# Moving a bias addition and two units of neighbour sums in a two-layer graph attention kernel

## The chip, the cores and the metric

The kernel runs on one core of a Trainium2 chip. The metric is the device time of one launch in microseconds. Five engines work side by side: TensorE (PE, with its weight loads shown as PEld), VectorE (DVE), ScalarE (ACT), GpSimd (POOL) and SyncE (SP, which here only issues DMAs). The kernel is written by hand: each engine has one list of instructions which it runs in order, and semaphores are the only thing that orders the engines among each other.

## What is computed

Two graph layers over 2048 nodes with 512 features, each followed by a residual addition and a layer norm. The first is an attention over a dense 2048x2048 mask with 8 heads and then an MLP of four layers. The second scores 10000 edges, forms a softmax per node over the edges and all other allowed neighbours (whose score is zero), and multiplies the result with the node rows.

```python
# layer 1
h = jax.nn.elu(att @ Wh)                      # 8 heads
out = relu(enc @ W1.T + b1); out = relu(out @ W2.T + b2); out = relu(out @ W3.T + b3)
x = layernorm(x + (out @ W4.T + b4))
# layer 2
att = (q[sub] * k[obj]).sum(-1) / sqrt(64)     # per edge and head
scores[:, sub, obj] = att; scores = where(mask, -inf, scores); scores[:, i, i] = 1e-7
x = layernorm(x + (softmax(scores).sum(heads) / 8) @ x)
```

## The kernel before, in words

**Order of the stages.** First the loads, the transposes and the edge sort's first step, then the long attention loop (PE L735 and L750, fed by DVE L1386 and L1401), then the MLP (PE L758, L770, L782, L790), the q and k projections (PE L799 and L807), the gather stage, the statistics of the softmax, and the last pass (PE L942 and L955) with the second layer norm.

**The last MLP layer.** The node rows x lie in SBUF as `xs`, 16 tiles of 128 rows by 512. SP reloads them in two halves of 2 MB: the first at L481, the second at L483 once `sort_step` has reached 3, which is when DVE has written the slots of the sort (L1455). DVE then adds the bias row `b4_row` to a half in one instruction over 128x4096 elements (L1474). For each tile t, PE multiplies into one of two PSUM banks (L790, four passes of about 0.43 us; it waits on `y_ready` until tile t-2 has been taken out of that bank), DVE adds PSUM and `xs` (L1478), and takes the statistics (L1480). After the eighth tile of a half come eight small aggregations (L1487). Before the change the addition for tiles 8 to 15 stands between tile 7 and tile 8. After tile 12 DVE also inverts the first half's deviations and normalises tiles 0 and 1 (L1467, L1460), from which the projections start.

**The projections and the gather stage.** PE works through 16 tiles (L807) and their results go to DRAM. When all of q, k and x1 have landed, POOL begins to gather rows of k and q for 94 tiles of edges with indirect DMAs (L586, L593), rings of 5 and 3 buffers deep. DVE multiplies and reduces them (L1556, L1558), ACT takes exponentials (L1211), and PE adds them up by node (`guard_sums`, L849).

**The neighbour sums.** Beside this, PE needs 64 units of work that depend on nothing in the gather stage: `neighbour_sums(step)` multiplies the adjacency with three parts of x1, 12 matmuls (L830) per unit. `sums(n)` issues the next n units. They are dealt out by hand: 2 ahead, 4 in each of the 12 chunks of the gather stage (`FILL`), 1 at its end, and then single units after certain chunks of the two following passes: those in `FILL_LIMITS` in the pass over L912, which spreads the per-node limit to the edges, and those in `FILL_SEGMENTS` in the pass over L927, which sums the edge weights by node. Unit 51 (the fourth of the last group) releases the first of four reloads of x1 (`parts_free`, L514), and unit 63, the last, lets POOL go on with its last gather (L602, L611) and ACT copy the sums out (L1197).

**Between the gather stage and the second pass.** After the last `guard_sums`, DVE adds a constant (L1594), ACT takes a logarithm, DVE scales and rounds (L1596 to L1598). PE clears PSUM bank 4 (L902) after the first of these and begins L912 after the last. In the pass over L912, chunks 0 to 7 release DVE's subtraction, ACT's exponential and DVE's splitting into parts (L1601 to L1609, `p_ready`), for which the pass over L927 waits; chunks 8 to 11 release the second half of that.

Of the kernel before, what the change touches and what calls it, by code (L numbers as in the profile page):

```python
# [54 lines left out]
def build(nc, a):  # L55
    ds = bass.ds
    with ExitStack() as ctx:
# [306 lines left out]
                   + [(s, 16) for s in qk_dma + x1_dma])  # L364
        CHUNKS = SP_ // CH
        FILL = (1, 1, 1, 1)
        FILL_LIMITS, FILL_SEGMENTS = (0, 2, 4, 6, 8, 10), (0, 1, 3, 4, 6, 7, 9)
        Q_POS = (1, 3, 5, 7)
        Q_TILES = [c * CH + p for c in range(1, CHUNKS) for p in Q_POS if c * CH + p < ST]
        Q_ROWS = [t for t in range(ST) if t not in Q_TILES]  # L370
# [11 lines left out]
        def _(sp):  # L382
# [113 lines left out]
            for n, t in enumerate(Q_TILES):  # L496
                if n == 0 or t // CH != Q_TILES[n - 1] // CH:
                    c = t // CH
                    _, ks = nc.values_load_multi_w_load_instructions(
                        k_off[0:1, c * CH:(c + 1) * CH], engines=[mybir.EngineType.SP], min_val=0, max_val=KW * (NT - 1),  # L500
                        skip_runtime_bounds_check_because="the table is clamped to the last node tile")
                if n >= 2:
                    sp.wait_ge(q_spread, n - 1)
                sp.dma_start(q_node[n % 2], q_dram[ds(ks[t % CH] * (P // KW), P), :]).then_inc(node_in[n % 2], 16)
# [111 lines left out]
        def _(pe):  # L616
# [220 lines left out]
            def node_tiles(c):  # L837

                _, vals = nc.values_load_multi_w_load_instructions(
                    k_off[0:1, c * CH:(c + 1) * CH], engines=[mybir.EngineType.PE], min_val=0, max_val=KW * (NT - 1),  # L840
                    skip_runtime_bounds_check_because="the table is clamped to the last node tile")
                return vals

            def guard_sums(c):
                pe.wait_ge(sort_step, 4)
                pe.wait_ge(e1_ready, c + 1)
                ks = node_tiles(c)
                for k in range(min(CH, ST - c * CH)):
                    last = mm(ps[:, 4, ds(ks[k], H)], Ob[:, c * CH + k, :], e1b[:, c * CH + k, :], start=False, stop=False,  # L849
                              skip_group_check=True)  # L850
                last.then_inc(e1_ps, 1)
# [29 lines left out]
            step = 2  # L881
            def sums(n):
                for s in range(step, min(step + n, NB * NT)):
                    neighbour_sums(s)
                return min(step + n, NB * NT)

            one_hot_transposed(0)
            for c in range(CHUNKS):
                spreads = [n for n, t in enumerate(Q_TILES) if t // CH == c]
                for place, units in enumerate(FILL):  # L890
                    step = sums(units)
# [5 lines left out]
                    guard_sums(c - 1)  # L897
            step = sums(1)
            guard_sums(CHUNKS - 1)

            pe.wait_ge(stat_dve, 1)
            mm(ps[:, 4, :], zero[:, :], zero[:, :].unsqueeze(1).broadcast_to([P, 4, P]), start=True, stop=False, skip_group_check=True)  # L902
# [3 lines left out]
            for c in range(CHUNKS):  # L906
# [9 lines left out]
                if c in FILL_LIMITS:  # L916
                    step = sums(1)

            for c in range(CHUNKS):
# [9 lines left out]
                if c in FILL_SEGMENTS:  # L929
                    step = sums(1)  # L930
# [314 lines left out]
        def _(dve):  # L1245
# [3 lines left out]
            def own_step(ins):  # L1249

                own[0] += 1
                ins.then_inc(dve_own, 1)
                dve.wait_ge(dve_own, own[0])
# [203 lines left out]
            def normalised(t, u, slot_turn):  # L1457
                dve.wait_ge(hi_done, t + 1)
                dve.wait_ge(x1_dma[u], slot_turn * 16 + 16)
                v.tensor_scalar(y[u], xs[:, ds(t, 1), :].rearrange("p o n -> p (o n)"),  # L1460
                                var[:, ds(t, 1), 0:1].rearrange("p o n -> p (o n)"),
                                rstd[:, ds(t, 1)], ALU.subtract, ALU.mult).then_inc(x1_ready, 1)

            def inverted(n):
                part = slice(n % 2 * NT // 2, (n % 2 + 1) * NT // 2)
                dve.wait_ge(dev_ready, n + 1)
                v.reciprocal(rstd[:, part], rstd[:, part]).then_inc(rstd_ready, 1)  # L1467
                dve.wait_ge(rstd_ready, n + 1)

            dve.wait_ge(b4_in_s, 16)  # L1470
            for half, landed in enumerate((x_res_in, x_late_in)):
                part = slice(half * NT // 2, (half + 1) * NT // 2)
                dve.wait_ge(landed, 16)
                own_step(v.tensor_tensor(xs[:, part, :], xs[:, part, :],  # L1474
                                         b4_row[:, :].unsqueeze(1).broadcast_to([P, NT // 2, F]), ALU.add))
                for t in range(half * NT // 2, (half + 1) * NT // 2):
                    dve.wait_ge(z4_ps, t + 1)
                    v.tensor_tensor(xs[:, t, :], ps[:, 6 + t % 2, :], xs[:, t, :], ALU.add).then_inc(y_ready, 1)  # L1478
                    dve.wait_ge(y_ready, t + 1)
                    v.bn_stats(stats[:, t, :], xs[:, t, :]).then_inc(st_ready, 1)  # L1480
                    if t == NT - 4:
                        inverted(0)
                        for u in range(2):
                            normalised(u, u, 0)
                dve.wait_ge(st_ready, (half + 1) * NT // 2)
                for t in range(half * NT // 2, (half + 1) * NT // 2):
                    v.bn_aggr(var[:, t, :], stats[:, t, :]).then_inc(var_ready, 1)  # L1487
# [173 lines left out]
            def places(c):  # L1661

                _, offs = nc.values_load_multi_w_load_instructions(
                    r_off[0:1, c * CH:(c + 1) * CH], engines=[mybir.EngineType.DVE], min_val=0, max_val=r_place(NT - 1),
                    skip_runtime_bounds_check_because="the table is clamped to the last node tile")
                return offs
# [63 lines left out]
```

## Time and profile before

| What | Value |
|---|---|
| median of 3 runs | 1160.47 us (1157.04 to 1164.07) |
| the profiled execution | 1162.41 us, its span 1160.7 us |
| PE busy | 1074.5 us, 93% of the span |
| DVE busy | 850.1 us, 73% |
| POOL busy | 632.1 us, 54% |
| ACT busy | 323.8 us, 28% |
| mean granted PE clock | 0.963 of 2.4 GHz |

The span is counted from the first to the last instruction; all times in the rows below are microseconds from its start. In a timeline the number in brackets is how long the engine had been idle before the instruction, and what ended that. The chain of work that ended last is followed back from the last instruction, at each step to what released it.

### The profile page before, as it was taken

Reading aid. Unit: us, or ns where it says so; the run is one execution under the profiler, and the core shown is the slowest. Engines: PE = TensorE matmul, PEld = TensorE weight load, DVE = VectorE, ACT = ScalarE, POOL = GpSimd, SP = SyncE. Lnnn points to the kernel's source line nnn. Section 1 sums busy time; section 2 is a strip of 40 time slices with the busy share of each in tenths; the row PEclk is TensorE's granted clock in tenths of the full one; section 3 lists DMA queues with packets and bytes.
Section 4 is the critical chain, followed back from the end, with each engine's and each line's share of the span. In section 5 each row is a group of like instructions: output and inputs, shape, how many; then the busy total and the mean of one; then the engine's idle time right before and its main releaser. Section 6 shows DMA issues by size and latency. Waiting matters only on the chain.

```text
span 1160.7 us, 13177 instructions
## 1 busy us (share of the span) xinstructions
PE 1074.5 (93%) x3655; PEld 504.9 (43%) x3679; DVE 850.1 (73%) x1473; ACT 323.8 (28%) x513; POOL 632.1 (54%) x581
## 2 busy tenths in 40 slices
PE   6998999999999999999998999987999998959990
PEld 3554454444444444444443444433444443534440
DVE  3844798989999999999757655567777774167776
ACT  1366651120011102000169233330210112043442
POOL 1045677787788888200037772027777777067750
PEclk9998999999999999999999999998999998968995
DMA  8655432111111111001130133237888887357753
GB/s 251 255 206 182 126 101 64 28 29 28 28 32 33 28 28 28 28 28 28 44 120 2 65 110 114 108 109 220 261 254 272 265 263 211 132 185 205 208 164 145
DMA packets 73932, 144.72 MB, mean 125 GB/s; under 512 B 27054, under 2 KB 28283, under 8 KB 71323
## 3 DMA queue, kind: packets, MB, share of 16 engines
q1 hardware_dynamic: 43898, 79.98, 20.5%
q0 software_dynamic: 29408, 63.08, 18.5%
q10 hardware_dynamic: 576, 1.05, 0.3%
q8 instruction: 25, 0.41, 0.1%
q14 instruction: 25, 0.20, 0.0%
HBM read 126.73 MB, written 17.33 MB: 124 GB/s over the span
## 4 chain that ended last, share of the span: by engine, by line
PE 75%; POOL 10%; DVE 7%; issue 4%; DMA 2%; ACT 1%; SPq 0%; DVEq 0%; ACTq 0%; POOLq 0%
PE ps L750 28%; PE ps L807 9%; PE ps L735 8%; PE ps L955 7%; POOL arena L586 6%; PE ps L643 5%; PE ps L830 4%; POOL arena L593 4%; PE ps L758 2%; PE ps L790 2%; PE ps L655 1%; PE ps L681 1%; PE ps L942 1%; DMA arena<-q_dram,srt 1%; DVE arena L1386 1%
## 5 line engine op out<-in xcount | busy, mean ns | idle before, releaser
L750 PE MATMUL ps<-arena 128*128 128x512 f32 x768 | 329.8, 592 | 0.0
L1401 DVE SCALAR_TENSOR_TENSOR arena<-arena,q_col,adjT 128x512 f32<-128x512 f32 x384 | 279.3, 748 | 26.4 <-PE ps L750 3.2
L750 PEld LDWEIGHTS ps<-arena 128*128 128x128 f32 x768 | 145.9, 190 | 183.7 <-issue 117.6
L571 POOL DMA_INDIRECT s_dram<-pay,addr x80 | 86.4, 1080 | 148.0 <-DVE addr L1455 123.9
L556 POOL DMA_INDIRECT t_dram<-eid,tidx x80 | 97.9, 1224 | 117.3 <-DVE tidx L1295 59.4
L830 PE MATMUL ps<-U,adjT 128*128 128x512 bf16 x492 | 152.0, 388 | 5.1 <-ACT adjT L1197 3.6
L586 POOL DMA_INDIRECT arena<-k_dram,srt x94 | 94.9, 1010 | 88.4 <-DMA k_dram<-arena 60.1
L735 PE MATMUL ps<-arena 128*128 128x512 f32 x256 | 115.3, 605 | 2.9 <-DVE arena L1386 2.9
L564 POOL DMA_INDIRECT t_got<-t_dram,tidx x80 | 104.3, 1304 | 24.4 <-issue 24.4
L807 PE MATMUL ps<-WT,arena 128*128 128x512 f32 x256 | 112.6, 593 | 1.6 <-ACT arena L1144 1.6
L559 POOL DMA_INDIRECT ef<-in_adj,fn_i x80 | 98.4, 1229 | 25.8 <-issue 25.8
L1386 DVE SCALAR_TENSOR_TENSOR arena<-arena,q_col,adjT 128x512 f32<-128x512 f32 x128 | 92.9, 748 | 12.8 <-PE ps L735 7.0
L830 PE MATMUL ps<-arena,adjT 128*128 128x512 bf16 x252 | 97.6, 387 | 0.1
L1677 DVE TENSOR_TENSOR adjT<-ps,adjT 128x512 f32 x94 | 65.0, 692 | 22.9 <-DVE adjT L1677 12.4
L830 PEld LDWEIGHTS ps<-U,adjT 128*128 128x128 fp8e4 x512 | 48.5, 99 | 66.2 <-issue 17.3
L735 PEld LDWEIGHTS ps<-arena 128*128 128x128 f32 x256 | 48.2, 193 | 63.1 <-issue 46.9
L807 PEld LDWEIGHTS ps<-WT,arena 128*128 128x128 f32 x256 | 47.4, 190 | 55.4 <-issue 55.4
L1064 ACT ACTIVATE den<-arena 128x512 f32 (+1 forms) x16 | 10.1, 631 | 218.5 <-DVE arena L1357 218.5
L611 POOL DMA_INDIRECT arena<-x_dram,srt x44 | 42.0, 954 | 49.0 <-PE ps L830 34.8
L593 POOL DMA_INDIRECT arena<-q_dram,srt x51 | 55.8, 1094 | 20.5 <-issue 11.6
L1558 DVE TENSOR_REDUCE WT<-adjT 128x8 f32<-128x512 f32 x94 | 64.5, 686 | 3.2
L643 PE MATMUL ps<-arena 128*128 128x512 f32 x128 | 60.9, 622 | 4.8 <-DMA arena<-in_W 4.8
(293 smaller groups left out, 1292.5 us busy)
## 6 DMA issues: line engine op xcount, KB each, us to landing
arena<-in_adj SPq DMA_DIRECT2D x16, 1024.0 KB, 5.1
arena<-q_dram SPq DMA_DIRECT2D x43, 256.0 KB, 3.8
arena<-r_dram SPq DMA_DIRECT2D x30, 256.0 KB, 3.2
adjT<-f_dram SPq DMA_DIRECT2D x4, 1280.0 KB, 10.5
den<-rden_dram SPq DMA_DIRECT2D x32, 128.0 KB, 2.9
U<-in_x SPq DMA_DIRECT2D x2, 2048.0 KB, 9.2
x_dram<-arena SPq DMA_DIRECT2D x16, 256.0 KB, 2.1
q_dram<-arena SPq DMA_DIRECT2D x16, 256.0 KB, 2.0
```

The lines of the kernel that those rows point to most:

```text
L556: nc.gpsimd.indirect_dma_start(out=t_dram, out_offset=bass.IndirectOffsetOnAxis(ap=tidx[:, t:t + 1], axis=0), in_=eid[:, t:t + 1], in_offs ...
L559: nc.gpsimd.indirect_dma_start(out=adj_got[:, t:t + 1], out_offset=None, in_=adj_flat, in_offset=bass.IndirectOffsetOnAxis(ap=fn_i[:, t:t ...
L564: nc.gpsimd.indirect_dma_start(out=t_got[:, t:t + 1], out_offset=None, in_=t_dram, in_offset=bass.IndirectOffsetOnAxis(ap=tidx[:, t:t + 1] ...
L586: nc.gpsimd.indirect_dma_start(out=k_rows[t % KR], out_offset=None, in_=k_dram, in_offset=bass.IndirectOffsetOnAxis(ap=srt[:, t, 1:2], axi ...
L593: nc.gpsimd.indirect_dma_start(out=q_rows[g % QR], out_offset=None, in_=q_dram, in_offset=bass.IndirectOffsetOnAxis(ap=srt[:, t, 0:1], axi ...
L643: last = mm(ps[:, 4 + i % 2, :], xT[i % 2][:, k * P:(k + 1) * P], W_in[:, k, :], start=(k == 0), stop=(k == KT - 1))
L735: mm(ps[:, 2 * (m % 2) + u, :], Us[u][:, j, :], Pw[j % NP_BUF], start=(j == 0), stop=(j == NT - 1)).then_inc(P_free, 1)
L750: mm(ps[:, 2 * v + u, :], Us[u][:, j, :], Pw[j % NP_BUF], start=(j == 0), stop=(j == NT - 1)).then_inc(P_free, 1)
L807: last = mm(ps[:, 4 + w, :], x1T[u][:, k * P:(k + 1) * P], wT[k], start=(k == 0), stop=(k == KT - 1))
L830: last = mm(ps[:, i, :], adj8[:, j, (4 * g + i) * P:(4 * g + i + 1) * P], rhs, start=(j == 0 and part == 0), stop=(j == NT - 1 and part == 2))
L1386: v.scalar_tensor_tensor(out=Pw[j % NP_BUF], in0=r_b[u], scalar=q_col[:, j, u:u + 1], in1=adjT[:, j, m * BLK:(m + 1) * BLK], op0=ALU.max, ...
L1401: v.scalar_tensor_tensor(out=Pw[j % NP_BUF], in0=r_b[u], scalar=q_col[:, j, ds(hp * 2 + u, 1)], in1=adjT[:, j, ds(b * BLK, BLK)], op0=ALU.max,
```

## The change

The program of DVE issues both bias additions of L1474 first, the second one as soon as the second half of x has landed, and only then the loop over the tiles; the eight aggregations stay where they are. The program of PE issues two further units directly behind the last `guard_sums`, ahead of the wait for DVE and of L902. The lists of the two passes become shorter by one unit each and their places shift by one chunk; the number of units stays 64.

```diff
-        FILL_LIMITS, FILL_SEGMENTS = (0, 2, 4, 6, 8, 10), (0, 1, 3, 4, 6, 7, 9)
+        FILL_LIMITS, FILL_SEGMENTS = (1, 3, 5, 7, 9), (0, 2, 4, 6, 8, 10)
...
             step = sums(1)
             guard_sums(CHUNKS - 1)
+            step = sums(2)

             pe.wait_ge(stat_dve, 1)
...
                 own_step(v.tensor_tensor(xs[:, part, :], xs[:, part, :],
                                          b4_row[:, :].unsqueeze(1).broadcast_to([P, NT // 2, F]), ALU.add))
+            for half in range(2):
                 for t in range(half * NT // 2, (half + 1) * NT // 2):
                     dve.wait_ge(z4_ps, t + 1)
                     v.tensor_tensor(xs[:, t, :], ps[:, 6 + t % 2, :], xs[:, t, :], ALU.add).then_inc(y_ready, 1)
```

## Rows read from the trace of the kernel before

**Rows 1.** The page: the chain that ended last, and one group of instructions
```profile
PE 75%; POOL 10%; DVE 7%; issue 4%; DMA 2%; ACT 1%; SPq 0%; DVEq 0%; ACTq 0%; POOLq 0%
...
L1677 DVE TENSOR_TENSOR adjT<-ps,adjT 128x512 f32 x94 | 65.0, 692 | 22.9 <-DVE adjT L1677 12.4
```

**Rows 2.** Timeline of DVE, last MLP layer: start, duration, instruction, idle before
```profile
595.01 4.42 DVE L1474 TENSOR_TENSOR U<-U,b_row 128x4096 f32<-128x4096 f32 x1
613.51 0.69 DVE L1478 TENSOR_TENSOR U<-ps,U 128x512 f32<-128x512 f32 x1 [14.08 <-PE ps L790]
...
626.91 0.64 DVE L1487 BATCH_NORM_AGGREGATE var<-stats 128x2 f32<-128x6 f32 x8
627.47 4.39 DVE L1474 TENSOR_TENSOR U<-U,b_row 128x4096 f32<-128x4096 f32 x1
...
636.07 0.69 DVE L1478 TENSOR_TENSOR U<-ps,U 128x512 f32<-128x512 f32 x1 [1.43 <-PE ps L790]
...
639.50 0.69 DVE L1478 TENSOR_TENSOR U<-ps,U 128x512 f32<-128x512 f32 x1 [0.30 <-PE ps L790]
...
642.21 0.68 DVE L1478 TENSOR_TENSOR U<-ps,U 128x512 f32<-128x512 f32 x1
```

**Rows 3.** Timeline of PE in the same stage
```profile
611.52 17.33 PE L790 MATMUL ps<-WT,arena 128*128 128x512 f32 x40
632.64 12.29 PE L790 MATMUL ps<-WT,arena 128*128 128x512 f32 x24 [3.79 <-DVE U L1478]
```

**Rows 4.** The one line L483, second half of x: start, time to landing
```profile
L483 SPq DMA_DIRECT2D U<-in_x x1: 390/390/390, 595.1 to 595.1; - x1
...
DMA to landing us min/median/max: 9.2/9.2/9.2
```

**Rows 5.** Timeline of POOL: scatter, first gather, first gather of the last pass
```profile
628.68 4.02 POOL L571 DMA_INDIRECT s_dram<-pay,addr  x1 [0.30 <-issue]
...
768.48 1.00 POOL L586 DMA_INDIRECT arena<-k_dram,srt  x1 [60.06 <-DMA k_dram<-arena]
...
1021.92 0.95 POOL L611 DMA_INDIRECT arena<-x_dram,srt  x1 [34.76 <-PE ps L830]
```

**Rows 6.** Stretches: length, busy of PE, PEld, DVE, ACT, POOL; clock, DMA, GB/s
```profile
784.00:968.00 184.00, 168.08 (x764) 77.02 (x778) 136.71 (x213) 25.48 (x44) 142.12 (x138) 0.98 0.81 256
...
979.00:981.00 2.00, 1.86 (x5) 0.75 (x5) 0.00 (x0) 0.00 (x0) 1.56 (x2) 0.50 0.75 176
```

**Rows 7.** The chain in order of time: one unit before and one after the gap
```profile
968.24 2.59 PE ps L830 x12
...
979.14 4.78 PE ps L830 x11
```

**Rows 8.** Timeline of PE from the end of the gather stage on
```profile
973.97 0.83 PE L849 MATMUL ps<-WT,arena 128*128 128x8 bf16 x6 [0.35 <-issue]
975.18 1.12 PE L902 MATMUL ps<-zero 128*128 128x512 f32 x2 [0.38 <-DVE WT L1594]
977.19 0.43 PE L912 MATMUL ps<-WT,adjT 128*128 x3 [0.88 <-DVE WT L1598]
...
983.75 0.55 PE L912 MATMUL ps<-WT,adjT 128*128 x16
...
986.75 0.86 PE L912 MATMUL ps<-WT,adjT 128*128 x16
...
1000.42 0.62 PE L927 MATMUL ps<-WT,arena 128*128 128x25 bf16 x8
...
1021.48 0.65 PE L927 MATMUL ps<-WT,arena 128*128 128x25 bf16 x14
```

**Rows 9.** Timeline of DVE in the same stretch
```profile
976.17 0.23 DVE L1598 CAST WT<-WT 128x128 f32<-128x128 bf16 x1
993.81 0.69 DVE L1601 TENSOR_TENSOR WT<-WT,ps 128x512 f32<-128x512 f32 x1 [17.41 <-PE ps L912]
...
996.86 0.69 DVE L1609 TENSOR_TENSOR WT<-WT 128x512 bf16<-128x512 f32 x1
```

## The prediction

> **What bounds the kernel now.** I read the chain that ended last first, because the change moves work and adds none. PE carries 75% of it, POOL 10% and DVE 7% [rows 1]; so an edit counts only where PE, or in the gather stage POOL, stands still. Then I read the timelines of DVE and PE around the two places that are edited, and last the waits of whoever comes behind them, to see whether time won there reaches the end.
>
> In the last MLP layer PE sets the pace until tile 7. The second bias addition then holds DVE from 627.47 for 4.39 us [rows 2]. PE has only two banks ahead of it, so it stops for 3.79 us and goes on at 632.64 [rows 3]; tile 10 reaches DVE late even then, 1.43 us after DVE was free for it [rows 2]. Between the gather stage and the second pass PE waits twice for DVE (0.38 and 0.88 us) and stands for the loading of its registers between (0.35 us before and more inside the first chunk of L912) [rows 8], and the granted clock falls to 0.50, the 1.2 GHz level, so that the unit behind the gap takes 4.78 us [rows 6, 7] where one takes 2.59 us at the full clock [rows 7].
>
> **Part one: the second bias addition.** Removed from between tiles 7 and 8: 4.39 us of DVE. It goes behind the first one, which ends at 595.01 + 4.42 = 599.43 [rows 2]. There it must wait for the second half of x, which is issued at 595.1 and takes 9.2 us [rows 4], so it starts at about 604.4 and ends at 608.8. DVE's next work, tile 0, starts at 613.51 after 14.08 us of idleness, released by PE [rows 2]. The cover is therefore 613.5 - 608.8 = 4.7 us, and the addition costs nothing there. Queued behind that new wait on DVE are the tiles and nothing else; SP issues nothing in between, and ACT waits for DVE only in the statistics of tile 7.
>
> What DVE does after tile 7: the eight aggregations start at 626.91 and end where the addition now starts, 627.47 [rows 2]. Tile 8 thus starts at 627.5 and no longer at 631.9 (627.47 + 4.39). From there on the pace is PE's again. Tile 0 reaches DVE at 613.51, and the first stretch of PE's work, 40 passes of 0.43 us, gives 1.72 us a tile [rows 2, 3]. So tile 12 comes at 613.51 + 12 x 1.715 = 634.1; before, it came at 639.50 [rows 2]. That is 5.4 us: 4.39 of the addition, and 1.0 that PE lost in addition, because it restarted at half clock. After tile 12 the order is the same as before (one inversion and two normalisations, then tile 13, which before started at 642.21 [rows 2]), so I carry 5.4 us on. ACT must have the first deviations by then; it takes them right behind the aggregations, so they stand ready some 5 us ahead.
>
> Does this lead arrive? The projections are a chain of PE work that begins with the normalised tile 0. POOL's first gather waits for the last of k and had then been idle for 60.06 us [rows 5]: the sort was long finished, so nothing on POOL holds the lead back. One thing there looks dangerous and is not: a scatter of POOL took 4.02 us while the bias addition ran [rows 5]. The moved addition will hold another scatter in the same way, but 60.06 us of idleness absorb it. The gather stage itself depends on its own rings and on POOL's issue rate, of which POOL is busy 142.12 us of 184 [rows 6]; it should slide forward whole. I take 5.4 us; the bounds are 4.4 us (only the addition itself) and 5.5 us.
>
> **Part two: two units in the gap.** Before, PE's work from the end of the last `guard_sums` (973.97 + 0.83 = 974.8) to the end of the first unit behind it (983.75) took 8.95 us [rows 8]. In it are L902, one chunk of L912, one unit, and idleness. After the change PE runs two units first: 974.8 + 2 x 2.59 = 980.0. DVE finishes L1598 at 976.17 + 0.23 = 976.4 [rows 9], long before, so the waits no longer stop PE, and the register loads stand behind 24 queued matmuls. L902 is two passes of the form of L790's, of which 40 took 17.33 us [rows 3], so 0.87 us for two: L912 begins at about 980.9.
>
> From 983.75 to the end of the pass over L927, 1021.48 + 0.65 = 1022.1, there are 38.4 us [rows 8], with 12 units, chunks 1 to 11 of L912 and all of L927. After the change the same stretch has 11 units and chunks 0 to 11: 38.4 - 2.59 + 0.45 (8 of the small matmuls, of which 16 take 0.86 [rows 8]) = 36.3 us. It ends at 980.9 + 36.3 = 1017.2 instead of 1022.1. That is 4.9 us. The units now lie between pairs of chunks everywhere, and I take off 0.4 us for small matmuls that hid behind units less well: 4.5 us. In other words about 2.3 us of idleness and 2.2 us of slow clock. The lower bound is 2.3 us, if the clock falls anyway; the upper 5.2.
>
> What is late next in that stretch? The pass over L927 waits for the first parts. They are released by chunk 7 of L912; DVE began on them at 993.81 and ended at 996.86 + 0.69 = 997.55, and L927 began at 1000.42, so there are 2.9 us of slack [rows 8, 9]. The change keeps two units and four chunks between chunk 7 and L927, so the slack stays. The first reload of x1 is released by unit 51, which now ends near 977.4 instead of 983.8; the transfer lands beside POOL's gathers, and nobody waits for it until much later. The last unit gives POOL the sign to go on at 1021.92 [rows 5]. It used to have 14 small matmuls behind it and now has 6, so this release gains about 0.3 us less than the end of the pass, 4.2 us. The last pass takes 94 additions on DVE of 692 ns each, whose idleness is mostly a wait for the one before [rows 1]; so DVE paces it and not POOL, and its start, which hangs on the end of the pass over L927 through a chain on DVE, moves forward with that. So the 4.5 us should reach the end.
>
> On the clock I weigh one rule. The row shows the clock at 0.50 after PE had been mostly idle for 3 us, and eleven matmuls at the low level [rows 6, 7]. The Trainium skill, page "TensorE: Matmul & The Clock Gate", section "What's actually happening", says that the number of slow matmuls at a restart differs between runs, 6, 11 or 14 in one kernel. By the row the clock's share is 2.2 us; as an estimate from that page it would be between 1.2 and 2.8 us, at 0.2 us each, and the whole gain between 8.9 and 10.5 us.
>
> **Sum.** 5.4 + 4.5 = 9.9 us. The profiled execution took 1162.4 us for a span of 1160.7 (1.7 us lie around it), which gives 1152.5 us. It lies 1.9 us above the median of the three runs, 1160.5; from that the result is 1150.6, and I say 1151.
>
> **Rivals.**
> First, the clock falls all the same (the two units only delay the idleness, or PE's queue still stops on the register loads). For it: those loads show as idleness before L849 even with a unit ahead [rows 8]. Against it: DVE is done 3.6 us before the two units end. Gain 5.4 + 2.3 = 7.7 us, 1153 us.
> Second, the lead of part one is lost in the gather stage. POOL, DMA and PE all run near their limits there (142, 0.81 and 168 of 184 us) [rows 6], and a shift might make the rings stop differently. Against it: every start in that stage hangs on one event, the landing of k. Gain 4.5 us, 1156 us.
> Third, on the other side: the second half of x lands late. All tiles now wait for it, where before eight of them did not. Below 613.5 - 4.4 = 609.1 it costs nothing; beyond, each microsecond delays tile 0, and once the transfer takes 9.2 + 4.7 + 5.4 = 19.3 us part one is a loss; a loss of the whole change needs 23.8 us. At 32 us it would be 1169. The row says 9.2 us with nothing but small scatters beside it [rows 4], so this is unlikely.
> Fourth, the change does not do what it says: the gap's idleness belongs to something behind the units and part one is absorbed as well; about 1160 us.
>
> **How the numbers follow.** Forecast 0.70; first rival 0.13; second 0.09; third 0.03; fourth 0.05. The forecast's own range is 1147 to 1155: bounds of the parts (6.7 to 10.7 us) and a median that is itself known only to about 2 us, from runs 7 us apart. To leave out no more than 2 in 10 the range needs the second rival: 1146 to 1157. A measurement of this kernel can tell about 0.5%, 5.8 us, from no change, that is below 1154.7. The forecast lies beyond that in nine of ten cases, the first rival in most, the second not: faster 0.79, same 0.17, slower 0.04.
>
> **What would show it.** In the changed trace the two additions of L1474 start near 595 and 604.4, DVE's idleness before tile 0 falls to about 5 us, L790 runs without a stop at tile 10, and the first gather of POOL starts near 763.1. In the gap, two full-clock units stand between L849 and L902, L912 starts without a wait, the clock stays at 1.00, and the pass over L927 ends near 1012.2 (5.4 and 4.5 us earlier, so by 9.9 in all). The prediction is wrong if POOL starts early but the gather stage ends where it did, if the clock falls again in the second pass, or if L927 waits for `p_ready`.

## The result, and the profile after

The changed kernel takes 1153.31 us (median of 5 runs, 1151.33 to 1154.42) against 1160.59 us before (5 runs, 1157.04 to 1164.07). The ratio is 0.9934 with a 95% interval from 0.991 to 0.9959: 7.3 us faster by the medians, where 9.9 us were forecast: inside the forecast's range, but nearer to the first rival's 7.7 us and 1153 us than to its point. Its profiled execution took 1153.77 us for a span of 1151.9 us.

The timeline of DVE in the last MLP layer of the changed kernel (start, duration, instruction, idle before) answers to [rows 2]. The added lines move L1474 to L1475 and L1478 to L1480:

```profile
595.38 4.42 DVE L1475 TENSOR_TENSOR U<-U,b_row 128x4096 f32<-128x4096 f32 x1
604.79 4.46 DVE L1475 TENSOR_TENSOR U<-U,b_row 128x4096 f32<-128x4096 f32 x1 [4.99 <-DMA U<-in_x]
613.82 0.69 DVE L1480 TENSOR_TENSOR U<-ps,U 128x512 f32<-128x512 f32 x1 [4.58 <-PE ps L790]
...
627.22 0.64 DVE L1489 BATCH_NORM_AGGREGATE var<-stats 128x2 f32<-128x6 f32 x8
627.78 0.66 DVE L1480 TENSOR_TENSOR U<-ps,U 128x512 f32<-128x512 f32 x1
...
634.35 0.69 DVE L1480 TENSOR_TENSOR U<-ps,U 128x512 f32<-128x512 f32 x1 [0.30 <-PE ps L790]
```

Part one does what was expected: the addition waits for the transfer, ends 4.58 us before it is needed, and tile 8 follows directly on the aggregations. The timeline of PE, first of the changed kernel and then of the kernel before, shows what comes of it:

```profile
611.83 27.81 PE L790 MATMUL ps<-WT,arena 128*128 128x512 f32 x64
640.43 0.66 PE L799 MATMUL ps<-ident,arena 128*128 128x128 f32 x4 [0.79 <-DVE U L1480]
642.72 5.25 PE L807 MATMUL ps<-WT,arena 128*128 128x512 f32 x8 [1.63 <-ACT arena L1145]
```

```profile
645.71 0.66 PE L799 MATMUL ps<-ident,arena 128*128 128x128 f32 x4 [0.78 <-DVE U L1478]
648.00 3.69 PE L807 MATMUL ps<-WT,arena 128*128 128x512 f32 x8 [1.63 <-ACT arena L1144]
```

All 64 passes now run in one piece (before: two pieces, 17.33 and 12.29 us, with 3.79 us between [rows 3]), and the projections begin 5.3 us earlier. But their first eight matmuls took 5.25 us here and 3.69 before. POOL's timeline shows that this time is gone when the gathers begin, 3.75 us earlier and not 5.3 [rows 5]:

```profile
764.73 1.00 POOL L586 DMA_INDIRECT arena<-k_dram,srt  x1 [56.25 <-DMA k_dram<-arena]
```

Between the gather stage and the second pass the timeline of PE answers to [rows 8]:

```profile
967.89 0.80 PE L849 MATMUL ps<-WT,arena 128*128 128x8 bf16 x6 [0.64 <-issue]
...
973.72 1.02 PE L903 MATMUL ps<-zero 128*128 128x512 f32 x2
974.58 0.55 PE L913 MATMUL ps<-WT,adjT 128*128 x16
...
991.80 0.43 PE L928 MATMUL ps<-WT,arena 128*128 128x25 bf16 x3
992.92 0.68 PE L928 MATMUL ps<-WT,arena 128*128 128x25 bf16 x5 [0.68 <-issue]
...
997.73 0.56 PE L928 MATMUL ps<-WT,arena 128*128 128x25 bf16 x16
```

The gap is closed: two units (968.8 to 973.7), L903 and L913 follow without a wait, 5.9 us from the end of `guard_sums` to the start of L913 where 6.1 were forecast. From there on the forecast misses. But inside the first chunk of L928 there is now a wait of 0.68 us that was not there before, and the unit behind it runs from 993.45 to 997.7, 4.3 us. The clock over two stretches (columns as in [rows 6]: PEclk stands behind POOL's count) says why:

```profile
991.00:993.00 2.00, 1.32 (x20) 0.97 (x18) 0.62 (x2) 0.42 (x1) 0.00 (x0) 1.00 0.00 0
...
994.00:997.00 3.00, 3.00 (x9) 1.03 (x7) 0.29 (x1) 0.00 (x0) 0.00 (x0) 0.51 0.00 0
```

It falls to 0.51 behind the new wait. DVE's timeline answers to [rows 9]:

```profile
970.10 0.23 DVE L1600 CAST WT<-WT 128x128 f32<-128x128 bf16 x1
985.24 0.69 DVE L1603 TENSOR_TENSOR WT<-WT,ps 128x512 f32<-128x512 f32 x1 [14.91 <-PE ps L913]
...
988.28 0.70 DVE L1611 TENSOR_TENSOR WT<-WT 128x512 bf16<-128x512 f32 x1
...
1014.59 0.56 DVE L1615 TENSOR_REDUCE WT<-ps 128x128 f32<-128x384 f32 x1 [20.30 <-PE ps L928]
```

The first parts are ready at 988.98, 2.8 us ahead of L928, so DVE is not what PE waits for. The prediction had named one such fall as a sign of being wrong ("if the clock falls again in the second pass"), and expected 1.00 throughout; the clock fell again, one pass later than the gap. The row of before that answers to the last one:

```profile
1022.17 0.56 DVE L1613 TENSOR_REDUCE WT<-ps 128x128 f32<-128x384 f32 x1 [19.18 <-PE ps L927]
```

From the end of the last `guard_sums` (968.69, before 974.80) to the first instruction of DVE behind the pass (1014.59, before 1022.17) it is 45.90 us against 47.37: 1.5 us won, not 4.5.

**The ledger.** I cut each of the 13 profiles of this study at six events. Every number is the difference of two starts or ends in the timelines, in us: *MLP* from tile 0 on DVE to the first transposing matmul of the projections (L799), *proj* from there to POOL's first gather, *gather* to the end of the last `guard_sums`, *pass* to DVE's first instruction behind L927, *rest* to the end of the span. Columns not affected by the edit should agree between kernels, apart from what varies by itself. Two rows do not have the same work in the same columns as the rest. In "unit ahead" a unit that the others with the new lists have in *pass* is in *gather*. In "dry run" one unit runs behind the event that ends *pass*. A unit is 2.59 us, so their *pass* compares with the others as 46.5 and 48.45, and the *gather* of "unit ahead" as 206.3.

| profile | tile 0 at | MLP | proj | gather | pass | rest |
|---|---|---|---|---|---|---|
| before | 613.51 | 32.20 | 122.77 | 206.32 | 47.37 | 138.53 |
| before, again | 612.63 | 33.46 | 122.75 | 207.67 | 47.63 | 138.36 |
| late load, order before | 613.15 | 31.97 | 122.78 | 208.14 | 46.58 | 138.18 |
| idle work in the gap | 612.99 | 33.51 | 124.18 | 206.33 | 45.71 | 137.78 |
| units only | 613.41 | 33.63 | 124.24 | 205.86 | 44.71 | 138.65 |
| bias only | 613.37 | 26.51 | 124.46 | 203.38 | 47.57 | 138.51 |
| changed | 613.82 | 26.61 | 124.30 | 203.96 | 45.90 | 137.31 |
| changed, again | 612.17 | 26.56 | 122.75 | 205.67 | 46.28 | 138.17 |
| evenly dealt | 613.67 | 26.63 | 124.45 | 202.64 | 43.35 | 137.56 |
| evenly dealt, awake | 613.50 | 26.71 | 122.76 | 207.62 | 43.51 | 137.20 |
| dry run | 612.79 | 26.63 | 122.74 | 208.52 | 45.86 | 137.36 |
| unit ahead | 613.05 | 26.69 | 124.25 | 208.90 | 43.91 | 137.60 |
| late load, changed | 619.86 | 28.73 | 122.75 | 209.09 | 44.52 | 137.65 |

The first pair of profiles differs by 8.8 us in span, and 2.4 us of that is the gather stage, which turns out to vary by itself (below).

### The profile page after: what moved, and what is told of

The parts are those of the page before. It is cut to its first block, busy times and chain, and to the rows that moved or that the text cites. A ratio compares the mean times of both kernels' runs of the same rounds, so it can differ in the third digit from the quotient of the medians.

```text
span 1151.9 us, 13177 instructions
## 1 busy us (share of the span) xinstructions
PE 1070.8 (93%) x3655; PEld 505.0 (44%) x3679; DVE 850.6 (74%) x1473; ACT 323.5 (28%) x513; POOL 626.7 (54%) x581
## 3 DMA queue, kind: packets, MB, share of 16 engines
HBM read 126.73 MB, written 17.33 MB: 125 GB/s over the span
## 4 chain that ended last, share of the span: by engine, by line
PE 76%; POOL 9%; DVE 6%; issue 4%; DMA 3%; ACT 1%; SPq 0%; DVEq 0%; ACTq 0%; POOLq 0%
PE ps L750 29%; PE ps L807 10%; PE ps L735 8%; PE ps L956 7%; POOL arena L586 5%; PE ps L643 5%; PE ps L830 5%; POOL arena L593 4%; PE ps L790 2%; PE ps L758 2%; DMA arena<-k_dram,srt 2%; PE ps L655 1%; PE ps L681 1%; PE ps L943 1%; DVE arena L1387 1%
## 5 line engine op out<-in xcount | busy, mean ns | idle before, releaser
L559 POOL DMA_INDIRECT ef<-in_adj,fn_i x80 | 95.3, 1191 | 24.6 <-issue 24.6
L611 POOL DMA_INDIRECT arena<-x_dram,srt x44 | 42.0, 954 | 47.9 <-PE ps L830 33.6
```

Source lines behind the costliest of these rows:

```text
L559: nc.gpsimd.indirect_dma_start(out=adj_got[:, t:t + 1], out_offset=None, in_=adj_flat, in_offset=bass.IndirectOffsetOnAxis(ap=fn_i[:, t:t ...
```

## The experiments

### Each part alone, and the changed kernel again

The first kernel has the new order of the additions and the unit lists of before:

```diff
-        FILL_LIMITS, FILL_SEGMENTS = (1, 3, 5, 7, 9), (0, 2, 4, 6, 8, 10)
+        FILL_LIMITS, FILL_SEGMENTS = (0, 2, 4, 6, 8, 10), (0, 1, 3, 4, 6, 7, 9)
...
             guard_sums(CHUNKS - 1)
-            step = sums(2)
```

> Only the bias addition is moved; the unit lists and the gap are as before. Theory (the parts add up, each where the trace of the changed kernel shows it): tile 12 of the last MLP layer comes 5.4 us earlier, the first projection too; if the clock stays up there the whole 5.3 us arrive, if it falls as in the changed kernel's profile only 3.7. So 4 to 5.5 us faster, ratio 0.995 to 0.9965, and the gap at the second pass looks as before (L912 starts 2.4 us after the last guard_sums, slow unit behind it). Rival (the shift makes the gather stage shorter by itself, 2.4 us in the changed kernel's profile): 7 to 8 us faster, ratio 0.993 to 0.994.

It took 1155.22 us (6 runs) against 1161.12 (17 runs), ratio 0.9943, interval 0.9923 to 0.9963: 6.6 us by the ratio. Its profile (timeline of PE) has the slow start of the projections and the old gap:

```profile
642.17 5.39 PE L807 MATMUL ps<-WT,arena 128*128 128x512 f32 x8 [1.63 <-ACT arena L1144]
...
970.10 0.43 PE L912 MATMUL ps<-WT,adjT 128*128 x3 [0.88 <-DVE WT L1599]
```

The time lies between what the two theories said. The ledger explains it: the MLP stage is 26.5 us, but before it is not 32.2 each time. It is 32.0 to 33.6 in five profiles with the old order, so part one is worth 5.5 to 7.1 us there.

The second kernel is the kernel before with the `sums(2)` and the lists of the change, and nothing else:

```diff
-        FILL_LIMITS, FILL_SEGMENTS = (0, 2, 4, 6, 8, 10), (0, 1, 3, 4, 6, 7, 9)
+        FILL_LIMITS, FILL_SEGMENTS = (1, 3, 5, 7, 9), (0, 2, 4, 6, 8, 10)
...
             guard_sums(CHUNKS - 1)
+            step = sums(2)
```

> Only the units are moved. Theory: the stretch from the last guard_sums to the end of the pass over L927 shrinks by about 1.5 us as in the changed kernel (47.4 to 45.9), not by the 4.5 of the prediction, because three chunks of small matmuls in a row (10, 11 and 0) run PE's queue dry and the clock falls there: a wait of about 0.7 us in the first chunk of L927 and one unit of 4.3 instead of 2.6 us. Total 1 to 2.5 us faster, ratio 0.998 to 0.999. Rival (that dip of the clock was chance of one execution): no wait inside the first chunk of L927 or no slow unit behind it, and 4 to 5 us faster, ratio 0.996.

1159.29 us (12 runs), ratio 0.9981, interval 0.9968 to 0.9995: 2.2 us by the ratio. In the timeline of PE the wait inside the first chunk is there, with no slow unit behind it in this execution, as the next chunk comes 3.2 us later:

```profile
1000.26 0.43 PE L928 MATMUL ps<-WT,arena 128*128 128x25 bf16 x3
1001.28 0.78 PE L928 MATMUL ps<-WT,arena 128*128 128x25 bf16 x5 [0.59 <-issue]
1004.49 0.95 PE L928 MATMUL ps<-WT,arena 128*128 128x25 bf16 x16
```

So the wait came back with the lists, and the fall of the clock behind it does not come every time. The two parts give 0.9943 x 0.9981 = 0.9924 together; they add up within the intervals.

The third is the changed kernel without any edit.

> The changed kernel once more, for a second profile. Theory: the wait inside the first chunk of L927 comes back, because it lies in the program; the slow clock at the first projection (8 matmuls in 5.25 us instead of 3.7) and the length of the gather stage (204 against 206 us) may come out otherwise, because the program there is the same as before. Time 1151 to 1155, ratio 0.993 to 0.995. Rival (all three are properties of the program): all three come back the same.

1154.17 us (6 runs), ratio 0.9933, interval 0.9912 to 0.9954, on the same chip as the two above. Three rows of its timeline of PE, to compare with the first profile:

```profile
641.02 3.69 PE L807 MATMUL ps<-WT,arena 128*128 128x512 f32 x8 [1.63 <-ACT arena L1145]
...
966.32 0.83 PE L849 MATMUL ps<-WT,arena 128*128 128x8 bf16 x6 [1.45 <-ACT WT L1212]
...
992.96 0.68 PE L928 MATMUL ps<-WT,arena 128*128 128x25 bf16 x5 [0.59 <-issue]
```

```profile
969.00:972.00 3.00, 3.00 (x11) 1.17 (x10) 0.00 (x0) 0.71 (x3) 2.35 (x3) 0.70 0.79 203
```

The wait in the first chunk returned (0.59 us), this time at full clock. The slow start of the projections did not: 3.69 us for the same eight matmuls in the same program. The gather stage took 205.67 us instead of 203.96. The theory holds in all three points. The clock fell at another place (second fence, columns as in [rows 6]): PE had waited 1.45 us for ACT ahead of the last `guard_sums`, and the two units in the gap took 6.65 us (967.22 to 973.87) instead of 5.2. So filling the gap does not keep the clock up in every execution. It did in the other six profiles with two units there.

### The units dealt out evenly

```diff
-        FILL_LIMITS, FILL_SEGMENTS = (1, 3, 5, 7, 9), (0, 2, 4, 6, 8, 10)
+        FILL_LIMITS, FILL_SEGMENTS = (1, 3, 5, 7, 9, 11), (1, 3, 5, 7, 9)
```

> The changed kernel, but with the 11 remaining units dealt evenly, one after each pair of chunks of both passes: FILL_LIMITS (1, 3, 5, 7, 9, 11), FILL_SEGMENTS (1, 3, 5, 7, 9). No three chunks stand in a row. Theory (the register loads of three unfilled chunks cause the wait and the clock's fall): no wait in the first chunk of L927, no slow unit, the stretch from the last guard_sums to the end of L927 falls from 45.9 to 42.5 to 43.5 us, and the kernel is 2 to 3 us faster than the changed one, about 10 us faster than before, ratio 0.991. Rival (PE waits there for DVE's p_ready or loses the clock anyway): the stretch stays within 0.7 us of 45.9.

1150.23 us (6 runs), ratio 0.991, interval 0.9888 to 0.9932. Beside the changed kernel on the same chip that is 3.9 us less by the medians, though their intervals overlap, and between their two profiles 3.0 us of the difference lies in the gather stage and 2.9 us in the pass. Between the chunks 10 and 11 of L913 and the first two of L928 there is a unit, and no wait (timeline of PE); the clock over the whole stretch is 1.00 (second fence, columns as in [rows 6]):

```profile
989.73 0.68 PE L913 MATMUL ps<-WT,adjT 128*128 x14
992.85 0.93 PE L928 MATMUL ps<-WT,arena 128*128 128x25 bf16 x16
```

```profile
966.60:1010.70 44.10, 43.56 (x345) 23.64 (x352) 5.89 (x14) 4.23 (x9) 10.47 (x12) 1.00 0.43 144
```

The pass is 43.35 us. The prediction of the change amounts to 47.4 - 4.5 = 42.9 us for this stretch: it described this kernel rather than the one that was made.

### Five chunks in a row

```diff
-        FILL_LIMITS, FILL_SEGMENTS = (1, 3, 5, 7, 9), (0, 2, 4, 6, 8, 10)
+        FILL_LIMITS, FILL_SEGMENTS = (1, 3, 5, 7, 9), (2, 4, 6, 8, 10, 11)
```

> The changed kernel with FILL_SEGMENTS (2, 4, 6, 8, 10, 11) in place of (0, 2, 4, 6, 8, 10): five chunks of small matmuls in a row (10, 11, 0, 1, 2) instead of three, the same number of units. Theory (a chunk without a unit runs PE's queue dry because its register loads take longer than its eight matmuls; the pass over L942, which has no units, shows 0.57 us of waiting per chunk): two more waits of 0.6 us in the first chunks of L927 and a fall of the clock in every profile, the stretch from the last guard_sums to the end of L927 1 to 3 us longer than the 45.9 to 46.3 of the changed kernel; 1 to 3 us slower than it, ratio to before 0.994 to 0.996. Rival (the wait of the changed kernel is for p_ready and not for loads): the stretch stays at 45 to 46.3 us, as p_ready comes no later.

The waits grow in number with the chunks that have no unit beside them (timeline of PE, then one stretch with the clock):

```profile
993.68 0.43 PE L928 MATMUL ps<-WT,arena 128*128 128x25 bf16 x3
994.70 1.07 PE L928 MATMUL ps<-WT,arena 128*128 128x25 bf16 x8 [0.58 <-issue]
996.36 1.09 PE L928 MATMUL ps<-WT,arena 128*128 128x25 bf16 x8 [0.59 <-issue]
998.02 0.70 PE L928 MATMUL ps<-WT,arena 128*128 128x25 bf16 x5 [0.57 <-issue]
```

```profile
997.00:999.00 2.00, 1.43 (x11) 0.93 (x11) 0.00 (x0) 0.00 (x0) 0.00 (x0) 0.50 0.00 0
```

Three waits of 0.57 to 0.59 us, each where a chunk loads the registers of the next, and the clock at half behind them. The bare chunks follow each other at 1.66 us, where two chunks behind two queued units took 0.4 us together (974.58 to 974.98 in the changed kernel): the price of a bare chunk is more than the wait that is seen in it.

The stretch is 45.86 us by the ledger, no more than the 44.5 to 46.3 of the four profiles with the lists of the change, but this does not speak against the theory's size. With these lists the last unit has moved behind the last chunk of small matmuls, and DVE's first instruction, which ends the stretch, no longer waits for it (first PE, then DVE):

```profile
1016.35 0.59 PE L830 MATMUL ps<-U,adjT 128*128 128x512 bf16 x2
```

```profile
1016.54 0.56 DVE L1615 TENSOR_REDUCE WT<-ps 128x128 f32<-128x384 f32 x1 [20.45 <-PE ps L928]
```

That unit runs where PE otherwise idles ahead of L943: the idleness there is 3.76 us instead of 6.45 in the changed kernel. With its 2.59 us the same work took 48.45 us, 2.2 to 2.6 us more than in the two profiles of the changed kernel, as expected (1 to 3). The time was 1154.46 us, ratio 0.994 (0.9922 to 0.9957), as expected but not to be told from the changed kernel. Even pairs with the last unit behind the last chunk were not tried.

### The clock in the gap, by itself

The kernel before, with three matmuls on zeros behind the last `guard_sums`; nothing reads their results:

```diff
             guard_sums(CHUNKS - 1)
+            for _ in range(3):
+                mm(ps[:, 5, 0:4*P], zero[:, :], zero[:, :].unsqueeze(1).broadcast_to([P, 4, P]), start=True, stop=True, skip_group_check=True)
```

> The kernel before, with three matmuls on zeros (2.6 us, results unused) behind the last guard_sums and nothing else changed. They take no unit out of the passes, so they can only keep the clock up in the gap. Theory of the prediction (2.2 us of the gain is clock, 2.3 us idleness filled): the first unit of the second pass takes 2.6 instead of 4.6 us, the stretch from the last guard_sums to the end of L927 falls from 47.4 to 45.2 us, the kernel is 1.5 to 2.5 us faster than before, ratio 0.998. Rival (the clock falls all the same, as zeros do not count or the idleness only moves): the stretch stays at 47 us or grows by the 2.6 us, ratio 1.000 to 1.002.

The timeline of PE in the gap:

```profile
976.18 0.83 PE L849 MATMUL ps<-WT,arena 128*128 128x8 bf16 x6 [1.07 <-ACT WT L1213]
976.87 2.82 PE L901 MATMUL ps<-zero 128*128 128x512 f32 x6
980.39 0.72 PE L914 MATMUL ps<-WT,adjT 128*128 x8
```

The next unit runs from 980.97 at full clock. The stretch is 45.71 us against 47.37, so the clock's share of this gap is 1.7 us by this pair of profiles, where I had put 2.2. By the unit behind the gap it is 1.6 to 2.5 us: 4.19 to 5.07 us in the four profiles with the gap as it was, 2.58 here. The work on zeros took no time of its own that shows: that unit starts 3.96 us behind the end of `guard_sums`, before 4.34. In total 1162.18 us, ratio 0.9991 (0.9975 to 1.0006): a gain of 1.7 us cannot be told from none in the total, only in the trace.

### The clock at the start of the projections

The evenly dealt kernel with one such matmul ahead of the first transposes and one and a half behind them:

```diff
+            mm(ps[:, 0, 0:4*P], zero[:, :], zero[:, :].unsqueeze(1).broadcast_to([P, 4, P]), start=True, stop=True, skip_group_check=True)
             pe.wait_ge(y_ready, NT)
...
             x1_transposed(0, 0)
+            mm(ps[:, 0, 0:4*P], zero[:, :], zero[:, :].unsqueeze(1).broadcast_to([P, 4, P]), start=True, stop=True, skip_group_check=True)
+            mm(ps[:, 0, 0:2*P], zero[:, :], zero[:, :].unsqueeze(1).broadcast_to([P, 2, P]), start=True, stop=True, skip_group_check=True)
```

> The evenly dealt kernel with three clearing matmuls on zeros more, results unused, in the two idle places of PE around the first transposes (0.8 and 1.6 us). They compute nothing that is needed. In four of six profiles so far PE's first eight matmuls of the projections took 5.2 to 5.4 us at half clock, in two 3.7. Theory (the idleness before them is what lets the clock fall): they take 3.7 us here, and the kernel gains up to 1.5 us against the evenly dealt one in executions where the clock fell, 0 to 1.5 in the median; ratio to before 0.989 to 0.991. Rival (zeros do not count as work for the clock, or the fall has another cause): still 5.2 us or more in the profile, and no gain or 0.2 us lost.

The timeline of PE at the start of the projections:

```profile
639.26 1.02 PE L793 MATMUL ps<-zero 128*128 128x512 f32 x2
640.21 0.66 PE L800 MATMUL ps<-ident,arena 128*128 128x128 f32 x4
642.50 3.69 PE L808 MATMUL ps<-WT,arena 128*128 128x512 f32 x8 [0.34 <-ACT arena L1148]
```

3.69 us, as the theory says. One profile is weak evidence, since without this work 6 of the 12 others also show 3.7 us. The total is 1152.14 us, ratio 0.9908 (0.9891 to 0.9925), against 0.991 for the evenly dealt kernel: no gain that could be measured. Whether the zeros prevent the dip each time stays open.

### The cover of the moved addition

In the changed kernel and in the kernel before, the second half of x is loaded 11 to 12 us later (issued at 606.2 and 607.0, before 595.1):

```diff
             sp.wait_ge(sort_step, 3)
+            sp.wait_ge(z3_sb, 2)
             sp.dma_start(xs[:, NT // 2:NT, :], x_view[:, NT // 2:NT, :]).then_inc(x_late_in, 16)
```

> The changed kernel with the load of the second half of x issued only when ACT has stored the second tile of the third MLP layer, about 12 us later (607.3 instead of 595.5). Theory (all tiles wait for the second half, cover 4.6 us): landing at 616.5, addition ends at 621, tile 0 at 621 instead of 613.8, PE stops on its two full banks and comes back at half clock, the first transposes of the projections 7 to 9 us later than in the changed kernel; the kernel takes 1160 to 1162 us, ratio 1.000. Rival (PE's banks and the idleness further on absorb it): below 1157 us.

> The kernel before with the same late load of the second half of x. Theory (the first eight tiles hide it, as the second addition comes at 627.5 and the load lands at 616.5): no change, ratio 0.998 to 1.002. Rival (the load itself disturbs something, for instance POOL's scatter or the SP queue behind it): slower by 1 us or more.

The changed order: 1165.10 us (12 runs), ratio 1.0022, interval 1.0005 to 1.0039, slower than the kernel before. In its timeline of DVE the addition waits for the transfer, and tile 2 for PE, which had stopped on its full banks:

```profile
615.39 4.43 DVE L1476 TENSOR_TENSOR U<-U,b_row 128x4096 f32<-128x4096 f32 x1 [17.07 <-DMA U<-in_x]
...
624.42 0.69 DVE L1481 TENSOR_TENSOR U<-ps,U 128x512 f32<-128x512 f32 x1 [1.83 <-PE ps L791]
```

Tile 0 comes 6.0 us later than in the changed kernel's profile and the first transposes 8.2 us later (648.59 against 640.43). The third rival's working has no term for those other 2.1 us: it counts only the delay of tile 0, and by it a half that lands at 615.4, 20.3 us after the old time of issue, would not yet have made the whole change a loss. The order of before took 1162.10 us with the same late load, ratio 0.9997 (0.9984 to 1.0011), and its second addition starts where it always did (627.11, before 627.47 [rows 2]). So the eight tiles did hide this delay, and the change gives this tolerance up for time. My 1160 to 1162 us for the late changed kernel was too low by 3 us; 209.09 us in its gather stage, the longest of all, may account for that much, which is not shown.

### One unit ahead of the last guard_sums

```diff
-            step = sums(1)
+            step = sums(2)
             guard_sums(CHUNKS - 1)
-            step = sums(2)
+            step = sums(1)
```

> The evenly dealt kernel with two units ahead of the last guard_sums and one behind it, instead of one and two. In five profiles PE waited 0.35 to 1.45 us ahead of that guard_sums, in the longer cases for ACT's exponential. Theory (a unit there fills that wait, and one unit of 2.6 us still covers the 1.6 us that DVE needs afterwards): no wait ahead of the last guard_sums, L912 starts without one, 0 to 1 us faster than the evenly dealt kernel, ratio to before 0.990 to 0.991. Rival (the guard_sums, now up to 2 us later, and L912 behind one unit only, open a new wait of PE for DVE's L1598): the same or up to 1 us slower than the evenly dealt kernel.

The timeline of PE:

```profile
972.60 0.29 PE L849 MATMUL ps<-WT,arena 128*128 128x8 bf16 x6
976.20 1.24 PE L913 MATMUL ps<-WT,adjT 128*128 x11
978.03 0.68 PE L913 MATMUL ps<-WT,adjT 128*128 x5 [0.60 <-issue]
```

The wait ahead of `guard_sums` is gone, and another has come in the second chunk of L913: with one unit there the loads for chunks 0 and 1 are covered and the third, for chunk 2, is not. The next unit took 4.12 us, so the clock fell there too. 1153.12 us, ratio 0.9928 (0.9914 to 0.9943), no better than the evenly dealt kernel's 0.991. The rival was right about the outcome, though the new wait is no wait for DVE: L1600 was done at 974.57, ahead of L913. Whether PE would have got through its loads in time if DVE had released them sooner was not tried.

### The kernel before, again

> The kernel before once more, one look, for a second profile of it. Theory (the gather stage, from POOL's first gather to the last guard_sums, varies between executions of one program by some us, and the changed kernel's 204 against 206 us there is not an effect of the change): between 203 and 209 us, other than 206.3 by a microsecond or more. Rival (it is fixed by the program): 206.3 within 0.5 us.

One execution, no edit: 1164.41 us, gather stage 207.67 against 206.32 us. It also shows that the restart in the MLP varies; the row answers to the second of [rows 3]:

```profile
631.76 13.54 PE L790 MATMUL ps<-WT,arena 128*128 128x512 f32 x24 [3.79 <-DVE U L1478]
```

The stop is the same, 3.79 us, and the same 24 passes take 13.54 us instead of 12.29.

## Why the prediction was right, and where it was wrong

**The bias addition and its cover.** Right to a few tenths: start 604.79 (604.4 forecast, though 595.1 + 9.2 is 604.3), cover 4.58 us (4.7), tile 12 at 634.35 with all of that stage 0.3 us late (634.1). The late load shows that the cover was what made it free.

**What the stop had cost.** I put 1.0 us on the slow restart, from one profile. Five profiles with the old order give 31.97 to 33.63 us for the MLP stage (mean 32.95), seven with the new one (the late load not counted) give 26.51 to 26.71 (mean 26.62). The part is worth 6.3 us on average, not 5.4. The mechanism was right and this term was undersized by 0.9. The Trainium skill, page "TensorE: Matmul & The Clock Gate", section "What's actually happening", says that one kernel had 6, 11 or 14 slow matmuls when it started, differently from run to run. That is about a kernel's start; the traces show the like after a stop inside a kernel, 1.3 us apart for one program.

**"I carry 5.4 us on".** In the profile, 1.5 us of it was lost in the first eight matmuls of the projections. No effect of the change shows in it: 5.1 to 5.4 us in six profiles and 3.7 in six, with both orders among either. The step failed only in treating one execution as the rule; twelve profiles do not show that it costs one order more than the other.

**The gather stage.** It was to slide forward whole. It was 2.4 us shorter in the first pair of profiles, but one program varies by 1.4 (before) and 1.7 us (changed) and all thirteen lie between 202.6 and 209.1 us, with no order by edit. There is one by chip: 202.6 to 205.9 us in the four profiles of one chip, 206.3 to 209.1 in the seven of the two others ("unit ahead" taken as 206.3), with and without the moved addition in both groups. So there is no sign that the lead is lost there (second rival), nor that the change gains there. What makes the stage vary, and whether the chip does, was not tried.

**The two units.** Filling the gap went as described: L913 without a wait, DVE's slack 2.8 us (2.9 forecast), and full clock in the gap in six of seven profiles. The step that failed is "the units now lie between pairs of chunks everywhere". They do not: chunks 10 and 11 of the one pass and chunk 0 of the next stand in a row, and there PE's queue runs dry on the register loads, 0.6 to 0.7 us. This is the first rival's mechanism ("PE's queue still stops on the register loads"), at a place that neither it nor the forecast had named. Four profiles with these lists give 44.5 to 46.3 us (mean 45.35), four with the lists of before and no filler 46.6 to 47.6 (mean 47.3): 1.9 us instead of 4.5. With the pairs made even the stretch is 43.35 and 43.51 us, 3.9 us below before. The prediction names the register loads and uses them for the gap alone. The 2.6 us by which the term was too large are, as an estimate from these profiles, three parts. The clock fell behind the new wait in one profile (1.7 us) and in the gap in another (1.5 us), 0.8 on average over the four. Without those dips the four have a mean of 44.6 us, 1.1 more than the even lists: the bare row. And 0.6 us are missing with even pairs too, for which I have no row. The Trainium skill, page "Advanced Engine Details and Errata", section "Sequencer Loop", lists that the sequencer pushes engine instructions into a queue and executes control instructions itself. The traces agree: 12 queued matmuls of a unit hide the register loads of two chunks, and in every profile with a third one in the row PE waits there.

**The clock's share of the gap.** 2.2 us forecast, 1.7 measured with work on zeros (one profile; 1.6 to 2.5 by the unit behind the gap).

**Sum.** 6.3 + 1.9 = 8.2 us from the stages; the totals give 7.3 and 7.7 us (ratios 0.9934 and 0.9933). The measured 7.3 lies within the forecast's range (6.7 to 10.7) partly by luck: one term was 0.9 too small and the other 2.6 too large. The mechanism of part one was right. Of part two the gap was right and the stretch behind it was not: the clock, forecast to stay at 1.00, fell again in both profiles of the changed kernel, once in the pass over L928 and once in the gap, and the total is that of the first rival (1153 us).

## What to carry to other kernels

Work that depends on nothing is best dealt so that every stretch in which an engine's queue drains has some beside it. Moving two units into a gap is worth little if their absence opens a smaller gap elsewhere: count the longest row of bare chunks after the move, not only the gap. Where a stage is cut by an event, look which work runs behind that event before two kernels are compared by it. And a step that costs nothing where it is moved to was often hiding something where it stood; here it was a transfer, and with the transfer late the new order loses.

## What the runs showed of the hardware

A stop of one length does not cost one price: after the same 3.79 us, the same 24 passes took 12.29 or 13.54 us, and eight matmuls after 0.8 and 1.6 us of idleness took 3.7 or 5.1 to 5.4 us. The clock also fell to half behind waits of PE of no more than 0.7 us (0.51 in the changed kernel, 0.50 in the dry run), and not behind the same wait in three others. Matmuls on zeros count as work for the clock: in the gap they held it at 1.00 and shortened the stretch by 1.7 us though they took 2.7 us themselves. And a scatter of POOL beside DVE's bias addition took about 4 us instead of 0.97. The timeline of POOL in the changed kernel shows it beside DVE's 604.79 to 609.25; the scatter that started together with the addition took its usual time, the next one did not:

```profile
604.79 0.97 POOL L571 DMA_INDIRECT s_dram<-pay,addr  x1 [0.30 <-issue]
606.06 4.03 POOL L571 DMA_INDIRECT s_dram<-pay,addr  x1 [0.30 <-issue]
```

It cost nothing here, since POOL idles 56 us before its gathers.
